# Sixteen key transfers replaced by four strided ones, and a new order for the last pair, in a pipelined transformer kernel in float32

## The chip, the cores and the metric

The kernel runs on one core of a Trainium2 chip. The core has a tensor engine (PE) that writes to PSUM, a vector engine (DVE), a scalar engine (ACT), GpSimd (POOL) and a queue engine (SP) that issues DMA transfers; the five run their own instruction streams and meet at semaphores. The metric is the device time of one launch in microseconds, as a median of several runs.

## What is computed

Sixteen sequences (`x`, 16 x 128 x 128) with a context each (120 x 128) go through two layers, all in float32. Layer 0 attends to the context, feeds a router with three experts and a gate, and adds the result. Layer 1 is windowed self-attention (16 heads of 8 channels, windows of 64, rolled by 32), cross-attention that keeps only the 16 largest of 120 scores of each head, and a SwiGLU MLP with 512 hidden channels. Each part is modulated by a condition vector. The parts that the change touches:

```python
qkv = h @ w_qkv + b_qkv
scores = jnp.einsum('bnqhd,bnkhd->bnhqk', q, k) / jnp.sqrt(jnp.float32(D))   # windows, D = 8, H = 16
...
scores = jnp.einsum('bqhd,bkhd->bhqk', q, k) / jnp.sqrt(jnp.float32(D))      # cross-attention
top_s, top_i = jax.lax.top_k(scores, TOPK)
attn = jax.nn.softmax(top_s, axis=-1)
...
return jax.nn.silu(a) * b @ w_m2 + b_m2
```

## The kernel before

The work is done for pairs of sequences, eight pairs in all (`PAIRS`). It is a software pipeline of four stages (`DEPTH = 4`), written out by hand: `iterations(body)` calls the `body` of each engine for i = 0 to 10, with `live`, the stages that have a pair in this iteration. Stage 0 (pair i) loads, normalises and scores the prototypes. Stage 1 (pair i1 = i-1) is the router, the experts, the gate and the window projections and scores. Stage 2 (pair i2 = i-2) is the window attention, its output, and the cross scores with the first part of the top-16. Stage 3 (pair i3 = i-3) is the rest of the top-16, the cross output and the MLP. Iterations 3 to 7 are full; in iteration 8 stage 0 is missing, in 9 stages 0 and 1, and iteration 10 has only stage 3 of the last pair. Iteration n has its window scores at 48.9, 96.3, 147.8, 198.0, 248.0, 301.8, 352.3 and 402.6 us for n = 1 to 8.

Every engine works its instructions in the order of its `body`, so an instruction that waits holds back all behind it. The order between engines is set by semaphores alone.

Heads. To score all heads with few matrix products, keys are spread into a block form: in `kbd1` and `kbdc` the four heads of a group of 32 channels lie in four columns blocks, and everything else is zero. A head owns 8 adjacent partitions. `spread` (L345) on SP copies them with one DMA for each of the 16 heads, for the window keys (k1T to kbd1) and for the cross keys (kcT to kbdc). For pair 0 ACT writes kbd1 itself with four masked activations (`hm`, `kb1`, L983). PE's `window_scores` (L1354) waits for the DMAs and then writes four banks; DVE's `window_shift` (L755) takes the maximum of each (L759) and subtracts it (L761); between the first and the second DVE makes the reciprocal of the prototype softmax (`prototypes_sum`, L734), which POOL's `prototypes_norm` (L457) needs.

Top-16. `top16` (L674) on DVE is 16 instructions of about 0.27 us and 8 short loads for a chunk of four heads; eight chunks (b, c) for each pair, five of them in stage 2 and three in stage 3. POOL subtracts the largest score (`shift`, L471; `shift_top` for the 16 kept ones), ACT makes the exponentials (`exps`, `exps_top`), POOL masks (`keep_top`, L490), PE transposes (`probs_T`, L1299), ACT copies to pcT (`pcT_copy`, L920), PE multiplies with the values (`cross_values`), ACT copies (`oc_copy`), POOL divides, and the output product, its gate (`gated`, y2T), transposes (`turned`) and DVE's `x_after_cross` (L789) follow. The MLP: `swiglu_in` writes a chunk to a PSUM bank of `M1_BANK` (two banks in turn), ACT makes sa and u, POOL multiplies (L469), PE's second product needs all four chunks, and y3T, its transposes and `x_after_swiglu` (x4, L794) end the pair. `probs_T` has two banks in turn too (`PCT_BANK`, 6 and 7).

`keep_busy` (L1240) are products whose result nobody reads. At the start the weights come over three queues; `fold_T` (L1245), `fold` and `fold_values` combine some of them; bias rows are transposed to columns (`bias_columns`, `cols`).

## Time and profile before

| | us |
|---|---|
| median of 3 runs | 496.33 |
| lowest and highest | 495.48, 496.70 |
| profiled execution: its own time | 491.92 |
| profiled execution: span, first to last instruction | 490.1 |
| busy in it: PE, DVE, ACT, POOL | 418.2, 372.8, 332.1, 268.2 |

The profiled execution is one more execution of the same program. All times inside the kernel, given as points on the span or as durations, are of this one. In the rows, "x16" is a count; a bracket at the end of a row is the time that the engine stood idle before the operation, and what released it. "L348" is a line of the kernel; SPq are issues on the DMA queue of SP. The granted clock of PE is 1.00 at 2.4 GHz and 0.50 at 1.2 GHz.

### The profile page before, as it was taken

What the parts mean: (1) busy time and instruction counts of PE and PEld (TensorE: products, weight loads), DVE (VectorE), ACT (ScalarE), POOL (GpSimd) and SP (SyncE); (2) the same over time, 40 slices, a digit from 0 to 9 for tenths busy, and PEclk for the clock granted to TensorE, in tenths of its full rate; (3) what the DMA queues carried; (4) which work ended last, traced back from release to release, by engine and by line L of the source; (5) the groups of instructions that cost most, each with busy time, mean ns of one, the idle gap of its engine ahead of it and who ended that gap; (6) DMA issues with size and microseconds to landing.
All of it is one profiled execution on the core that took longest, in us unless ns stands there. A gap on an engine that the chain in (4) does not pass through costs nothing.

```text
span 490.1 us, 12265 instructions
## 1 busy us (share of the span) xinstructions
PE 418.2 (85%) x3814; PEld 310.8 (63%) x3814; DVE 372.8 (76%) x1982; ACT 332.1 (68%) x785; POOL 268.2 (55%) x436
## 2 busy tenths in 40 slices
PE   8997799679988999799978998999789976686565
PEld 7796585458656965586556756785668555534443
DVE  2431548889999999989996899889999888789610
ACT  2344664567697868887885867887878685466434
POOL 6303114364776477737772676557664675547732
PEclk9998899579998999999999998999999988797699
DMA  8300001000100110011001000101010001100000
GB/s 237 114 1 22 14 9 34 22 25 9 32 11 22 37 32 10 22 36 32 11 22 37 24 13 23 40 9 29 22 43 11 3 24 31 33 0 2 22 1 11
DMA packets 21034, 13.87 MB, mean 28 GB/s; under 512 B 6100, under 2 KB 20490, under 8 KB 20970
## 3 DMA queue, kind: packets, MB, share of 16 engines
q1 hardware_dynamic: 18370, 9.67, 7.3%
q0 software_dynamic: 592, 2.03, 1.3%
q10 hardware_dynamic: 2008, 1.38, 1.0%
q8 instruction: 31, 0.51, 0.4%
q14 instruction: 33, 0.27, 0.2%
HBM read 6.06 MB, written 1.05 MB: 15 GB/s over the span
## 4 chain that ended last, share of the span: by engine, by line
PE 50%; SPq 13%; DVE 11%; issue 10%; ACT 6%; POOL 5%; DMA 3%; POOLq 0%; ACTq 0%; DVEq 0%
PE ps L1232 38%; SPq L348 13%; PE ps L1235 12%; DMA kbd<-k1T 3%; DVE m L759 2%; DVE d L761 2%; ACT p1T L952 1%; DVE S L682 1%; DVE Sb L689 1%; POOL E_ L476 1%; POOL z L452 1%; DVE top L679 1%; ACT d L1073 1%; DVE top L685 1%; POOL ln L449 1%
## 5 line engine op out<-in xcount | busy, mean ns | idle before, releaser
L495 POOL TENSOR_TENSOR E_<-E_,Sb 128x480 f32<-128x480 f32 x64 | 76.9, 1207 | 49.0 <-ACT E_ L933 49.0
L476 POOL TENSOR_TENSOR E_<-S,top 128x480 f32<-128x480 f32 x64 | 63.8, 998 | 21.5 <-DVE top L679 21.5
L689 DVE MATCH_REPLACE8 Sb<-top,S 128x120 f32<-128x120 f32 x256 | 65.7, 269 | 0.0
L682 DVE MATCH_REPLACE8 S<-top,S 128x120 f32<-128x120 f32 x256 | 65.6, 269 | 0.0
L679 DVE MAX8 top<-S 128x8 f32<-128x120 f32 x256 | 52.8, 269 | 4.0 <-ACT S L975 4.0
L685 DVE MAX8 top<-S 128x8 f32<-128x120 f32 x256 | 53.2, 271 | 0.0
L1232 PE MATMUL ps<-kbdc,qcT 32*128 32x480 f32 x128 | 49.7, 615 | 2.6 <-ACT S L975 1.5
L1235 PE MATMUL ps<-ident,E_ 128*120 128x128 f32 (+1 forms) x262 | 42.7, 303 | 7.1 <-DVE x L794 5.2
L1235 PEld LDWEIGHTS ps<-ident,E_ 128*120 128x120 f32 (+1 forms) x262 | 33.1, 151 | 21.1 <-ACT pcT L928 12.4
L933 ACT ACTIVATE E_<-E_ 128x480 f32<-128x480 f32 x64 | 38.2, 609 | 8.3 <-POOL E_ L476 8.2
L928 ACT COPY pcT<-ps 120x512 f32<-120x512 f32 x64 | 36.6, 586 | 7.6 <-PE ps L1235 7.4
L975 ACT ACTIVATE S<-ps 128x480 f32<-128x480 f32 x64 | 36.2, 587 | 5.4 <-PE ps L1232 5.4
L446 POOL TENSOR_SCALAR ln<-mv 128x2 f32<-128x2 f32 x32 | 7.2, 224 | 59.6 <-DVE mv L671 57.9
L1232 PE MATMUL ps<-h3T,wm 128*128 128x256 f32 x128 | 32.6, 400 | 5.2 <-ACT u L967 3.1
L947 ACT ACTIVATE hT<-ps,modm 128x128 f32<-128x128 f32 x96 | 27.4, 367 | 14.1 <-PE ps L1232 14.1
L469 POOL TENSOR_TENSOR u<-u,sa 128x256 f32<-128x256 f32 x32 | 22.9, 726 | 20.2 <-ACT u L967 19.5
L1232 PEld LDWEIGHTS ps<-h3T,wm 128*128 128x128 f32 x128 | 24.4, 198 | 12.0 <-ACT sa L961 6.1
L1232 PE MATMUL ps<-ident 128*128 128x128 f32 x204 | 28.9, 299 | 1.5 <-POOL ident L418 1.5
L1232 PE MATMUL ps<-nxT,ew 128*128 128x256 f32 x96 | 29.5, 389 | 0.0
L1232 PEld LDWEIGHTS ps<-ident 128*128 128x128 f32 x204 | 27.4, 214 | 3.0 <-POOL ident L418 1.5
L1232 PE MATMUL ps<-evT,ew 128*128 128x256 f32 x96 | 28.8, 380 | 0.5 <-issue 0.5
L759 DVE TENSOR_REDUCE m<-ps 128x8 f32<-128x512 f32 x32 | 21.8, 681 | 8.6 <-PE ps L1232 8.6
(228 smaller groups left out, 1023.3 us busy)
## 6 DMA issues: line engine op xcount, KB each, us to landing
kbdc<-kcT SPq DMA_DIRECT2D x128, 7.5 KB
kbd<-k1T SPq DMA_DIRECT2D x112, 8.0 KB
ew<-in_L_xcond_e_w ACTq DMA_DIRECT2D x1, 1152.0 KB
xM<-xA SPq DMA_DIRECT2D x8, 128.0 KB, 2.1
xB<-xM SPq DMA_DIRECT2D x8, 128.0 KB
c<-in_ctx SPq DMA_DIRECT2D x8, 120.0 KB, 2.2
vcM<-vcA SPq DMA_DIRECT2D x8, 120.0 KB, 3.1
vcB<-vcM SPq DMA_DIRECT2D x8, 120.0 KB, 2.5
```

Source lines behind the costliest of these rows:

```text
L348: sp.dma_start(dst[D * h:D * h + D, :, h % 4, :], src[D * h:D * h + D, :, :]).then_inc(moved, 16)
L476: g.tensor_tensor(E_[:, b, h:h + 4, :], S[:, b, h:h + 4, :], top[:, b, h:h + 4, 0:1].to_broadcast([L, 4, LC]), ALU.subtract) \
L495: g.tensor_tensor(E_[:, b, h:h + 4, :], E_[:, b, h:h + 4, :], Sb[:, b, h:h + 4, :], ALU.mult) \
L679: v.max(top[:, b, h, 0:8], S[:, b, h, :]).then_inc(max1_ok, 1)
L682: v.match_replace(S1[:, h % 4, :], top[:, b, h, 0:8], S[:, b, h, :], GONE).then_inc(rep1_ok, 1)
L685: v.max(top[:, b, h, 8:16], S1[:, h % 4, :]).then_inc(max2_ok, 1)
L689: v.match_replace(Sb[:, b, h, :], top[:, b, h, 8:16], S1[:, h % 4, :], GONE).then_inc(rep2_ok, 1)
L928: a.copy(pcT[:, 4 * c:4 * c + 4, :], bank(PCT_BANK[t], LC).rearrange("p (h t) -> p h t", h=4)) \
L933: a.activation(E_[:, b, 4 * c:4 * c + 4, :], E_[:, b, 4 * c:4 * c + 4, :], ACT.Exp).then_inc(E_ok, 1)
L975: a.mul(S[:, b, 4 * c:4 * c + 4, :], bank(SC_BANK[t], L, 0, 4 * LC) .rearrange("p (h k) -> p h k", k=LC), SC1).then_inc(S_ok, 1)
L1232: return t_.matmul(o, l, r, start=start, stop=stop)
L1235: return t_.transpose(o, x, ident[0:x.shape[0], 0:x.shape[0]])
```

## The change

Query and key channels are permuted inside each group of 32, so that head j of the group sits on partitions j, j+4, j+8 and so on. Four DMAs of 32 partitions with step 4 then spread the keys. The permuted weights are made once at the start: four raw matrices are loaded into scratch (`wraw`, inside Sb) and copied by POOL (`interleave`); the bias rows are permuted by DVE, transposed by PE (`mixed_columns`, into bank 5) and copied to `colm`; `fold_T`, which writes banks 4 and 5, waits for this copy. Scores do not change, since queries and keys are permuted alike.

In all iterations: y2 is gated on ACT before the window keys, and its transposes on PE stand before cross score 5; five idle products become two (`keep_busy`); on DVE the statistics of x1 stand before the second softmax sum, and x4 before the fourth window maximum.

In iteration 9: POOL shifts chunks 3 and 4 earlier, and ACT makes the exponentials of chunks 2 and 3 before it modulates h3T. For the last pair (iteration 10): `probs_T` and `swiglu_in` have banks of their own and lose waits, POOL's order has the shifts before the masks and the shift of the 16 kept scores last, ACT makes exponential 3 before it copies ocu, a Silu with no reader loads its table before h3T, and the second MLP product waits chunk by chunk.

```diff
+        LAST = PAIRS - 1
+
+        def pct_bank(j, t):
+
+            return [0, 1, 2, 3, 4, 5, 0, 1][t] if j == LAST else PCT_BANK[t]
+
+        def m1_bank(j, c):
+            return [0, 1, 2, 3][c] if j == LAST else M1_BANK[c]
+
...
             def spread(dst, src, moved):
 
-                for h in range(NH):
-                    sp.dma_start(dst[D * h:D * h + D, :, h % 4, :], src[D * h:D * h + D, :, :]).then_inc(moved, 16)
+                for n in range(4):
+                    sp.dma_start(dst[n:C:4, :, n, :], src[n:C:4, :, :]).then_inc(moved, 16)
...
-                for dst, src in ((wada[:, :, :], I["L1_xcond_w_ada"].rearrange("p (k n) -> p k n", n=C)),
+                for dst, src in ((wraw[:, 0:2, :], I["L1_xcond_w_qkv"][:, 0:2 * C].rearrange("p (k n) -> p k n", n=C)),
...
-                                 (wqkv[:, :, :], I["L1_xcond_w_qkv"].rearrange("p (k n) -> p k n", n=C)),
+                                 (wqkv[:, 2, :], I["L1_xcond_w_qkv"][:, 2 * C:3 * C]),
...
+            def interleave():
+                pool.wait_ge(w_far, 16 * N_FAR)
+                pool.wait_ge(w_mix, 32)
+                for n, dst in enumerate((wqkv[:, 0, :], wqkv[:, 1, :], wq[:, :], wkv[:, 0, :])):
+                    g.tensor_copy(mixed(dst), by_head(wraw[:, n, :])).then_inc(half_ok, 1)
...
                     if live == range(2):
+                        interleave()
                         zeros()
...
-                if 3 in live:
+                if 3 in live and i3 == LAST:
+                    shift(i3, 1, 2)
+                    keep_top(i3, 1, 1)
+                    widen(i3, 0)
+                elif 3 in live:
                     keep_top(i3, 1, 1)
                     widen(i3, 0)
                     shift(i3, 1, 2)
                 if 2 in live:
                     pool.wait_ge(pe_z2, after(i2 - 1, 1))
...
+                if 3 in live and i3 == LAST:
+                    shift(i3, 1, 3)
+                    keep_top(i3, 1, 2)
+                    divide(i3, 0)
+                    keep_top(i3, 1, 3)
+                    shift_top(i3, 1)
+                elif 3 in live:
...
                 if 2 in live:
                     keep_top(i2, 0, 1)
                     shift(i2, 0, 2)
+                    if live == range(2, DEPTH):
+                        shift(i2, 0, 3)
                 if 3 in live:
                     swiglu(i3, 0)
                     swiglu(i3, 1)
                 if 2 in live:
-                    shift(i2, 0, 3)
+                    if live != range(2, DEPTH):
+                        shift(i2, 0, 3)
+                    else:
+                        shift(i2, 1, 0)
                     shift_top(i2, 0)
...
             def bias_columns():
                 dve.wait_ge(su_pe, 1)
                 v.tensor_copy(cols[:, :], bank(3, C, 0, n_rows)).then_inc(su_dve, 1)
-                dve.wait_ge(su_dve, 1)
-                dve.wait_ge(hm_ok, 1)
-                v.tensor_scalar(kb1[:, :], hm[:, :], col("b_qkv", 1), None, ALU.mult).then_inc(hm_ok, 1)
+                dve.wait_ge(w_rows, 16 * N_ROW_LOADS)
+                v.tensor_copy(mixed(rowm[:, :]), by_head(rowt[:, :])).then_inc(hm_ok, 1)
+
+            def mixed_columns():
+                dve.wait_ge(fw_pe, 4)
+                v.tensor_copy(colm[:, :], bank(5, C, 400, 400 + n_rows)).then_inc(hm_ok, 1)
+                dve.wait_ge(hm_ok, 3)
+                v.tensor_scalar(kb1[:, :], hm[:, :], mixed_col("b_qkv", 1), None, ALU.mult).then_inc(hm_ok, 1)
...
                     experts(i1, 0)
                     experts(i1, 1)
                     residual(i1)
+                if 1 in live:
+                    stats(x1_ok, st1_ok, mv1_ok, x1, st1, mv1, i1)
                 if 3 in live:
                     softmax_sum(i3, 1)
-                if 1 in live:
-                    stats(x1_ok, st1_ok, mv1_ok, x1, st1, mv1, i1)
...
                 if 1 in live:
                     window_shift(i1, 1)
                     window_shift(i1, 2)
-                    window_shift(i1, 3)
                 if 3 in live and live != range(2, DEPTH):
                     x_after_swiglu(i3)
+                if 1 in live:
+                    window_shift(i1, 3)
...
-                if 3 in live:
+                if 3 in live and i3 < LAST:
                     oc_copy(i3, 0)
                     exps(i3, 1, 3)
+                elif 3 in live:
+                    exps(i3, 1, 3)
+                    oc_copy(i3, 0)
...
-                if 1 in live:
-                    window_keys(i1)
                 if 3 in live:
                     act.wait_ge(modb_ok, after(i3, 1))
                     act.wait_ge(pe_y2, after(i3, 1))
                     gated(2, y2T_ok, y2T, 6, of_back)
+                if 1 in live:
+                    window_keys(i1)
...
+                if live == range(3, DEPTH):
+                    a.activation(scond[:, :], cols[:, rows["cond"]:rows["cond"] + NB], ACT.Silu)
+                if live == range(2, DEPTH):
+                    exps(i2, 0, 2)
+                    exps(i2, 0, 3)
...
-                    exps(i2, 0, 2)
-                    exps(i2, 0, 3)
+                    if live != range(2, DEPTH):
+                        exps(i2, 0, 2)
+                        exps(i2, 0, 3)
                     exps_top(i2, 0)
...
             def fold_T():
                 pe.wait_ge(w_fold, 32)
+                pe.wait_ge(hm_ok, 3)
...
-                if t == 0:
+                if j == LAST:
+                    if t > 5:
+                        pe.wait_ge(pcT_ok, after(j, 8, t - 5))
+                elif t == 0:
                     pe.wait_ge(x4_ok, after(j - 1, 1))
...
-                    keep_busy(2, 14 if live == range(2) else 5)
+                    keep_busy(2, 14 if live == range(2) else 2)
...
@@ -1645,11 +1718,12 @@
                 if 1 in live:
                     if live == range(2):
                         pe.wait_ge(mods_ok, N_MODS)
+                        pe.wait_ge(half_ok, 6)
                     window_qk(i1)
+                if 3 in live:
+                    turned(7, y2T, y2T_ok, i3).then_inc(pe_y2t, 1)
                 if 2 in live:
                     cross_scores(i2, 5)
-                if 3 in live:
-                    turned(7, y2T, y2T_ok, i3).then_inc(pe_y2t, 1)
...
                 if 3 in live:
                     pe.wait_ge(x3_ok, after(i3, 1))
                     pe.wait_ge(h3T_ok, after(i3, 2))
-                    swiglu_in(0)
-                    pe.wait_ge(h3T_ok, after(i3, 2))
-                    swiglu_in(1)
-                if 3 in live:
-                    pe.wait_ge(sa_ok, after(i3, 4, 1))
-                    pe.wait_ge(ub_ok, after(i3, 4, 1))
-                    swiglu_in(2)
-                    pe.wait_ge(sa_ok, after(i3, 4, 2))
-                    pe.wait_ge(ub_ok, after(i3, 4, 2))
-                    swiglu_in(3)
+                    if i3 == LAST:
+                        pe.wait_ge(pcT_ok, after(i3, 8))
+                    swiglu_in(i3, 0)
+                    swiglu_in(i3, 1)
+                if 3 in live:
+                    if i3 < LAST:
+                        pe.wait_ge(sa_ok, after(i3, 4, 1))
+                        pe.wait_ge(ub_ok, after(i3, 4, 1))
+                    swiglu_in(i3, 2)
+                    if i3 < LAST:
+                        pe.wait_ge(sa_ok, after(i3, 4, 2))
+                        pe.wait_ge(ub_ok, after(i3, 4, 2))
+                    swiglu_in(i3, 3)
...
-                    pe.wait_ge(u_ok, after(i3, 4))
                     for c in range(HID // C):
+                        pe.wait_ge(u_ok, after(i3, 4, c + 1 if i3 == LAST else 4))
                         r = mm(bank(7, C, 0, TP), wm2[:, c, :], u[:, c, :], c == 0, c == HID // C - 1)
```

## Rows read from the trace of the kernel before

**Rows 1.** Page, first line of the profiled execution

```profile
span 490.1 us, 12265 instructions
```

**Rows 2.** Windows view: stretch, length, busy us of each engine, granted clock, DMA share, GB/s

```profile
184.90:234.60 49.70, 45.65 (x454) 33.80 (x452) 45.86 (x244) 40.75 (x98) 32.45 (x53) 1.00 0.09 25
```

**Rows 3.** Chain of waits around the keys of iteration 4: start, us, what

```profile
184.42 0.48 ACT k1T L987
...
195.97 1.86 DMA kbd<-k1T
```

**Rows 4.** Timeline of the DMA queue of SP: start, us, engine, line, operation

```profile
175.44 0.34 SPq L314 DMA_DIRECT2D x<-in_x  x1
...
176.85 0.86 SPq L368 DMA_DIRECT2D vcB<-vcM  x1
184.92 11.74 SPq L348 DMA_DIRECT2D kbd<-k1T  x16
```

**Rows 5.** Timeline of PE and of POOL about the window scores of iteration 4

```profile
197.97 1.52 PE L1232 MATMUL ps<-kbd,q1T 32*64 32x256 f32 x32 [1.30 <-DMA kbd<-k1T]
...
197.20 1.41 POOL L469 TENSOR_TENSOR u<-u,sa 128x256 f32<-128x256 f32 x2
200.65 0.59 POOL L457 TENSOR_TENSOR P0n<-P,r 128x240 f32<-128x240 f32 x1 [2.04 <-DVE r L734]
```

**Rows 6.** Waits of DVE, whole span: us in total, times, longest

```profile
DVE m L759 <- PE ps L1232: 8.6, 8, 2.7
DVE x L789 <- issue: 4.9, 6, 1.4
```

**Rows 7.** Timeline of PE, transposes of y2 in iteration 5

```profile
234.99 0.66 PE L1235 MATMUL ps<-ident,y2T 128*128 128x128 f32 x2
```

**Rows 8.** Timeline of DVE: idle time before the operation in brackets

```profile
50.07 0.69 DVE L759 TENSOR_REDUCE m<-ps 128x8 f32<-128x512 f32 x1 [0.41 <-PE ps L1232]
...
235.74 0.42 DVE L789 TENSOR_TENSOR x<-ps,xB 128x256 f32<-128x256 f32 x1 [0.71 <-issue]
...
403.70 0.69 DVE L759 TENSOR_REDUCE m<-ps 128x8 f32<-128x512 f32 x1 [1.94 <-PE ps L1232]
```

**Rows 9.** Timeline of PE at x4 (iteration 4), of DVE in iteration 9

```profile
204.92 0.65 PE L1235 MATMUL ps<-ident,E_ 128*120 128x128 f32 x4 [1.09 <-DVE x L794]
...
415.61 1.76 DVE L766 RECIPROCAL r<-ps 128x256 f32<-128x256 f32 x1 [1.94 <-PE ps L1232]
```

**Rows 10.** Start-up: timelines of PE, DVE and POOL

```profile
17.52 0.82 PE L1235 MATMUL ps<-ident,E_ 128*128 128x128 f32 x6
...
18.18 0.28 DVE L631 COPY gw<-ps 128x128 f32<-128x128 f32 x1
...
32.18 0.19 POOL L513 COPY modi<-modall 128x4 f32<-128x4 f32 x1 [13.37 <-DVE modall L611]
```

**Rows 11.** Drain: timelines of ACT, POOL, DVE and PE, and one group of lines

```profile
442.38 0.81 ACT L911 ACTIVATE h3T<-ps,modb 128x128 f32<-128x128 f32 x2 [1.83 <-PE ps L1235]
478.02 1.28 ACT L961 ACT_TABLE_LOAD   x1
...
442.87 1.00 POOL L476 TENSOR_TENSOR E_<-S,top 128x480 f32<-128x480 f32 x1
...
462.67 0.27 DVE L689 MATCH_REPLACE8 Sb<-top,S 128x120 f32<-128x120 f32 x1
...
468.73 1.08 PE L1232 MATMUL ps<-pcT,vbdc 120*32 120x128 f32 x32 [0.68 <-ACT pcT L928]
484.00 1.99 PE L1232 MATMUL ps<-u,wm 128*128 128x256 f32 x8 [1.73 <-POOL u L469]
...
L928 ACT COPY pcT<-ps 120x512 f32<-120x512 f32 x64 | 36.6, 586 | 7.6 <-PE ps L1235 7.4
```

**Rows 12.** Windows view of 300 to 304 us; timeline of PE at 264 us

```profile
300.00:304.00 4.00, 2.19 (x33) 1.59 (x34) 2.83 (x11) 3.90 (x10) 1.80 (x3) 0.88 0.16 47
...
264.55 0.32 PE L1232 MATMUL ps<-p1T,ones 128*32 128x64 f32 x7 [1.67 <-issue]
```

More of the change, by code:

```diff
@@ L587, in body @@
                     keep_top(i2, 0, 3)
-                    shift(i2, 1, 0)
+                    if live != range(2, DEPTH):
+                        shift(i2, 1, 0)
             iterations(body)
@@ L985, in window_keys @@
                     return
-                act.wait_ge(kbd1_in, after(w - 2, 16 * NH))
-                a.activation(k1T[:, :, :], two(bank(1, C, TP, 2 * TP)), ACT.Identity, bias=col("b_qkv", 1)) \
+                act.wait_ge(kbd1_in, after(w - 2, 64))
+                a.activation(k1T[:, :, :], two(bank(1, C, TP, 2 * TP)), ACT.Identity, bias=mixed_col("b_qkv", 1)) \
                     .then_inc(k1T_ok, 1)
@@ L992, in window_queries @@
                 act.wait_ge(pe_S1, after(w - 1, 4))
-                a.activation(q1T[:, :, :], two(bank(1, C, 0, TP)), ACT.Identity, bias=col("b_qkv", 0)) \
+                a.activation(q1T[:, :, :], two(bank(1, C, 0, TP)), ACT.Identity, bias=mixed_col("b_qkv", 0)) \
                     .then_inc(q1T_ok, 1)
@@ L997, in cross_keys @@
                 act.wait_ge(pe_ckv, after(w, 1))
-                act.wait_ge(kbdc_in, after(w - 1, 16 * NH))
-                a.activation(kcT[:, :, :], two(bank(3, C, 0, 2 * LC)), ACT.Identity, bias=col("b_kv", 0)) \
+                act.wait_ge(kbdc_in, after(w - 1, 64))
+                a.activation(kcT[:, :, :], two(bank(3, C, 0, 2 * LC)), ACT.Identity, bias=mixed_col("b_kv", 0)) \
                     .then_inc(kcT_ok, 1)
@@ L1076, in queries_copy @@
                 act.wait_ge(pe_qc, after(w, 1))
-                a.activation(qcT[:, :, :], two(bank(3, C, 0, TP)), ACT.Identity, bias=col("b_q")) \
+                a.activation(qcT[:, :, :], two(bank(3, C, 0, TP)), ACT.Identity, bias=mixed_col("b_q")) \
                     .then_inc(qcT_ok, 1)
@@ L1216, in body @@
                 if 2 in live:
-                    exps(i2, 0, 2)
-                    exps(i2, 0, 3)
+                    if live != range(2, DEPTH):
+                        exps(i2, 0, 2)
+                        exps(i2, 0, 3)
                     exps_top(i2, 0)
```

46 lines of the change are left out of this document (31 added, 15 removed).

## Prediction

> **What bounds the kernel now.** I read the time of the profiled execution first: 490.1 us of span [rows 1]. Then the busy time per stretch: one full iteration of the software pipeline (all four stages live) lasts 49.7 us, and in it the vector engine (DVE) works 45.86 and the tensor engine (PE) 45.65 [rows 2]. Two engines are full at once and neither is full alone, so what matters is the few waits on the loop between them, not a share of busy time. The reader should look for this loop. PE works without a hole from the router of pair i-1 to the first cross scores; DVE then works through the top-16 searches nearly without a hole to the window maxima; from there the work goes back to PE through the vector engine's first reciprocal, GpSimd (POOL) and ScalarE (ACT).
>
> The chain of waits then names the odd piece: behind the window keys (k1T) come sixteen DMA issues, the landing of the last, 1.86 us, and only then the window scores on PE [rows 3]. The DMA queue's timeline gives 11.74 us for the sixteen issues [rows 4]. That is long, but it mostly runs beside other work: PE stands only 1.30 us in front of the scores [rows 5]. The price of the key spread is therefore what DVE loses behind it, and the waits of DVE grouped by line give it: line 759 waits 8.6 us in 8 times for the window scores, and line 789 waits 4.9 us in 6 times for the transposed y2 [rows 6]. (The second is booked under "issue"; the PE transposes of y2 end 0.1 us before DVE starts, so I read it as PE [rows 7, 8].)
>
> **The change part by part.**
>
> *Four transfers for sixteen.* The channels of query and key are interleaved so that head h sits on every fourth partition. An issue of the old kind costs 0.69 us. No row shows a transfer over every fourth partition. Nearest from below: an input load of 96 partitions, 0.34 us; from above: the copy of 120 partitions inside SBUF, 0.86 us [rows 4]. If the cost went by partitions (32 for 8) it would be 2.9 us each, 11.7 in all and no gain; the 0.34 us for 96 partitions speaks against that. I take 0.73, so 2.9 us for four, and the keys are there some 9 us earlier; even at 1.5 us each they come before PE asks. The wait of line 759 goes, but for the one of pair 0 (0.41 us, ACT writes that block itself [rows 8]): 8.6 - 0.4 = 8.2 us. The largest are 2.7 us in iteration 2 [rows 6] and 1.94 us in iteration 8 [rows 8]; the other five are full iterations. The spread of the cross keys shrinks alike, but it is read an iteration later: nothing. What SP issues behind it (the copies xM, xB, vcM, the store) moves earlier: nothing waits for it.
>
> *What is late next there.* The scores would start 1.3 us earlier, end at 198.2, and PE then needs the product u, which POOL ends at 198.6 [rows 5]: PE keeps some 0.4 us of its wait. DVE does not depend on that: its first reciprocal comes right behind the first maximum, and POOL waits 2.04 us for just this reciprocal [rows 5]. So POOL, then ACT's exponentials, then the router's transposes move with DVE and the loop shortens by the full wait.
>
> *y2 transposed before cross scores 5; y2 gated before the window keys.* The transposes stand at 234.99 [rows 7], behind a cross score of 1 us and behind ACT doing the keys first; both go from in front of them, so y2T is there about 1 us earlier and DVE's 0.7 us is gone (up to 1.4 in iteration 8): 4.9 us in 6 iterations [rows 6]. Cost: the keys issue behind two short ACT operations, covered by the 9 us above.
>
> *x4 ahead of the fourth window maximum; statistics of x1 ahead of the softmax sum; three of five filler products removed.* Each opens room elsewhere: x4 comes 1.3 us earlier, but PE, which waits 1.09 us for it [rows 9], then meets ACT's exponentials, which are paced by POOL. In full iterations I count nothing. New wait: if x4's transposes are late, the fourth maximum stands behind it; its consumer has about 1.5 us of room. In iteration 9 there is no such pacing, DVE itself waits 1.94 us at line 766 [rows 9], and I count 1.0 us gain (0 to 1.9). The statistics fill a hole before the sum, but the next search waits for the scores anyway: 0. The fillers run while ACT still copies: 0.
>
> *Start-up.* The transposes of e_w2 start at 17.52 and now wait until DVE has copied the mixed bias columns. DVE ends its last fold copy at 18.46 [rows 10], then one copy and the way to PE: start at about 18.8 or 18.6 to 19.1. From here PE has no hole for 15 us, so 1.1 us loss (0.6 to 1.6). The interleaving copies of four weights on POOL (each between 0.3 and 1 us) lie in its 13.37 us without work before line 513 [rows 10]; POOL's longer DMA list too. Without that cover they would cost up to 4 us.
>
> *Drain, iterations 9 and 10.* Exponentials first is a loss at its place: ACT is to do exps of chunks 2 and 3 before h3T. Their input comes from POOL: chunk 2 ends at 443.87, chunk 3 a microsecond later, and with 0.6 us for the last exponential h3T starts at 445.4 where it starts at 442.38 [rows 11]. The MLP of pair 6 moves 3.0 us, and DVE stands 3 us more in front of x4, with the last two searches behind it. For the last pair the new order on POOL also puts the top-16 shift behind the last masking. I work forward: the last search ends at 462.9 now [rows 11] and then at about 466, masking 1.2, shift 0.6, its exponential 0.4, and four pcT copies of 0.59 behind it on ACT [rows 11]: about 470.6 for the cross product that starts at 468.73 now: +1.9 us (0 to +3, since the own PSUM banks and ocu behind the exponentials take waits away). At the end the table is loaded before h3T: the load of 1.28 us ends at 479.30, but the first chunk's product is not there until some 1 us behind h3T's end at 478.0, so 479.1: -0.2. The second MLP product takes 1.99 us behind u [rows 11]; with a wait for each chunk only its last quarter stays behind: -1.5. Drain in all: +0.2, taken as 0 (-3 to +2).
>
> The Trainium skill (ScalarE: Activation LUTs, What ACT_TABLE_LOAD costs) adds to such a load a drain of about 1.38 us, 2.66 in all. The row has the load start 0.01 us behind its neighbour and the next operation follow at once, so here it is 1.28; by the page the drain stage would be 1.4 us better than my sum.
>
> *Sum.* +1.1 - 8.2 - 4.9 - 1.0 + 0 = -13.0 us. 490.1 - 13.0 = 477.1 of span; the profiled execution's own time is 491.92, 1.8 more: 478.9. The median shown is 496.33, 4.4 above that execution; the same distance gives **483.3 us**.
>
> **The rivals.**
>
> *Partly covered.* The waits reappear: DVE stands for scores, for x4's transposes or at the router's maximum instead, because PE is as full as DVE [rows 2]. For it: 0.4 us of u is already visible. Against: either engine would still have 2 us free in an iteration of 48 us. If half of the 14.1 us comes back: gain 6, 490 us. An issue price by partitions ends near there too, since only 4.9 + 1.0 - 1.1 stay.
>
> *More than the waits.* After the key wait the clock falls: 0.88 at 300 to 304 us in a stretch where PE is busy 2.19 of 4 us [rows 12]. Without the hole PE may keep full clock. A clock of 0.88 for 4 us costs PE 0.5 us; with the slow tail behind it I take 0.6 in each of seven iterations: 4 us more, 479 us. [...]
>
> *Fetch holes.* Once PE stops for 1.67 us with no partner named ("issue"), in the middle of back-to-back products and while SP's copies move [rows 12]. The copies now come 9 to 18 us earlier and may meet such a stop elsewhere; each costs 1.7 us: within the first two cases. The skill (Runtime: NRT & Kernel Launch, Instruction fetch mechanics) calls the refill mostly hidden; if this is one, the row disagrees.
>
> *Slower.* Three fillers fewer in each iteration, and PE's waits moved: if the clock stood at half of full speed for 6 us of PE's work in each of the seven iterations with window keys, PE would work 3 us more, 48.65; with some 2 us of waits left the iteration lasts 50.7 against 49.7 [rows 2]: +7, with the start-up +8: 504 us. It decides from about 4 us at the low level in each iteration. Against it: the hole that goes (1.3 us) is larger than what three fillers fill, and they ran back to back with other products.
>
> **How the numbers follow.** A measurement of this kernel can tell about 0.3% (1.5 us) from no change. Forecast (480.5 to 487 us) 0.53; partly covered (487 to 494.8) 0.24; more than the waits (under 480.5) 0.12; no change that can be told 0.04; slower 0.07. The range that holds it 8 times in 10 reaches into both neighbours: 478.5 to 490.5. Faster 0.89, same 0.04, slower 0.07.
>
> **What would show it.** Four issues per spread, together near 3 us; line 759's waits near 0.4 in total, line 789's near 0; full iterations at 48.3 to 48.6 us; e_w2's transposes at about 18.8; h3T of iteration 9 some 3 us later against x3 than before. Wrong would be: DVE's busy share in full iterations staying at 92%, new waits of DVE at lines 794 or 739, or a granted clock below 0.95 there.

## The result, and the profile after

The changed kernel took 477.69 us (median of 4 executions, 470.82 to 479.28), the kernel before 496.51 beside it (495.48 to 499.26): ratio 0.957, 95% interval 0.946 to 0.968. Forecast were 483.3 us and a range of 478.5 to 490.5, so the sign was right and the time lies 0.8 us below the range. Two later measurements of the same two programs gave 479.94 and 479.20 us against 495.66 and 494.00 (ratios 0.973, 0.963 to 0.984, and 0.973, 0.967 to 0.978). The gain is thus 15 to 19 us where 13.0 were forecast.

The page of the changed kernel's profiled execution (479.28 us): the span, and the busy tenths and the granted clock of 40 slices (DVE and the clock).

```profile
span 476.9 us, 12005 instructions
...
DVE  2505334999899989998999899989979999698710
...
PEclk9699989888999999999999999999999999676879
```

From the slice that begins at 119 us to that of 393 us every digit of the clock is 9 (90% or more); the windows below show 1.00. Against the 490.1 us of [rows 1] the span is 13.2 us shorter, and 13.0 was my sum. That is partly luck, as the stretches show. I cut the span at the key spreads of iterations 3 and 8 and at x3 of pair 6:

| stretch | before | after | difference | forecast |
|---|---|---|---|---|
| start to the key spread of iteration 3 | 134.8 | 137.7 | +2.9 | -1.6 |
| five full iterations, 3 to 7 | 254.2 | 240.6 | -13.6 | -7.1 |
| key spread of iteration 8 to x3 of pair 6 | 49.1 | 45.4 | -3.7 | -4.3 |
| x3 of pair 6 to the end | 52.1 | 53.2 | +1.1 | +0.2 |

(The forecast column sorts my terms and adds up to -12.8, since the sum took the +0.2 of the drain as 0: +1.1 and the 2.7 at iteration 2 are in the first; 3.6 of the wait for the keys and 3.5 of the wait for y2T in the second; the rest of both and the 1.0 in iteration 9 in the third.)

The windows of the five iterations, from key spread to key spread; columns: stretch, length, busy us of PE, PE's weight loads, DVE, ACT and POOL, granted clock, DMA share, GB/s.

```profile
137.67:185.42 47.75, 44.51 (x447) 32.59 (x447) 45.43 (x245) 40.72 (x98) 32.38 (x53) 1.00 0.09 26
185.42:233.17 47.75, 44.52 (x447) 32.60 (x447) 45.42 (x245) 40.70 (x98) 32.39 (x53) 1.00 0.09 26
233.17:280.92 47.75, 44.52 (x447) 32.61 (x447) 45.41 (x245) 40.71 (x98) 32.37 (x53) 1.00 0.09 26
280.92:328.67 47.75, 44.50 (x447) 32.58 (x447) 45.42 (x245) 40.70 (x98) 32.36 (x53) 1.00 0.09 26
328.67:378.27 49.60, 44.80 (x447) 32.72 (x447) 45.47 (x246) 40.70 (x98) 31.21 (x48) 1.00 0.07 20
```

Before, the quiet iteration was 49.7 us [rows 2], but most were longer. Three of them in the same view:

```profile
134.76:184.92 50.16, 47.05 (x454) 35.14 (x452) 45.89 (x244) 40.55 (x98) 32.43 (x53) 0.97 0.09 25
...
234.60:288.11 53.51, 47.44 (x454) 34.65 (x452) 45.87 (x244) 40.72 (x98) 32.45 (x53) 0.97 0.09 23
288.11:338.88 50.77, 47.01 (x454) 35.04 (x452) 45.84 (x244) 40.55 (x98) 32.42 (x53) 0.97 0.09 25
```

The reader should see two different gains. The quiet iteration went from 49.67 to 47.75 us, five times 1.9 us. And the lengthening above the quiet one (5.8 us over five iterations before) went to 1.85 us, all of it in the last, where PE once stops for 1.56 us without a partner.

The key spread and DVE's wait at the scores (line 813, line 759 before) after the change, against [rows 4] and [rows 6]:

```profile
185.42 2.65 SPq L373 DMA_DIRECT2D kbd<-k1T  x4
188.17 0.55 SPq L398 DMA_DIRECT2D xM<-xA  x1
191.51 2.52 SPq L373 DMA_DIRECT2D kbdc<-kcT  x4
...
DVE m L813 <- PE ps L1297: 0.4, 1, 0.4
```

Four issues take 2.65 us, 0.66 each (forecast 0.73), and of 8.6 us of waits the 0.4 of pair 0 are left.

### The profile page after: what moved, and what is told of

It is laid out like the page before. It is cut to its first block, busy times and chain, and to the rows that moved or that the text cites. A ratio compares the mean times of both kernels' runs of the same rounds, so it can differ in the third digit from the quotient of the medians.

```text
span 476.9 us, 12005 instructions
## 1 busy us (share of the span) xinstructions
PE 409.8 (86%) x3773; PEld 301.8 (63%) x3773; DVE 373.4 (78%) x1984; ACT 332.2 (70%) x786; POOL 269.7 (57%) x441
## 4 chain that ended last, share of the span: by engine, by line
PE 46%; issue 15%; POOL 14%; ACT 13%; DVE 9%; DMA 1%; POOLq 0%; ACTq 0%; SPq 0%; DVEq 0%
PE ps L1297 36%; PE ps L1300 11%; POOL E_ L527 3%; POOL u L501 3%; POOL E_ L508 3%; ACT p1T L1008 2%; DVE Sb L743 2%; DVE S L736 2%; POOL ln L481 1%; ACT E_ L989 1%; DVE top L733 1%; ACT pcT L984 1%; DVE top L739 1%; POOL z L484 1%; ACT d L1129 1%
## 5 line engine op out<-in xcount | busy, mean ns | idle before, releaser
L1297 PE MATMUL ps<-kbdc,qcT 32*128 32x480 f32 x128 | 45.9, 621 | 2.4 <-ACT S L1031 1.5
L989 ACT ACTIVATE E_<-E_ 128x480 f32<-128x480 f32 x64 | 37.9, 603 | 13.6 <-POOL E_ L508 13.5
L1300 PE MATMUL ps<-ident,E_ 128*120 128x128 f32 (+1 forms) x262 | 39.9, 291 | 1.1 <-POOL E_ L527 0.9
L1300 PEld LDWEIGHTS ps<-ident,E_ 128*120 128x120 f32 (+1 forms) x262 | 31.6, 146 | 14.2 <-ACT pcT L984 10.1
L1297 PE MATMUL ps<-h3T,wm 128*128 128x256 f32 x128 | 33.6, 412 | 8.0 <-ACT h3T L967 4.0
L1297 PEld LDWEIGHTS ps<-h3T,wm 128*128 128x128 f32 x128 | 25.7, 207 | 14.7 <-issue 5.7
L1297 PE MATMUL ps<-ident 128*128 128x128 f32 x162 | 26.5, 324 | 1.5 <-POOL ident L443 1.5
L1297 PEld LDWEIGHTS ps<-ident 128*128 128x128 f32 x162 | 24.8, 237 | 3.2 <-issue 1.7
L1297 PE MATMUL ps<-pcT,vbdc 120*32 120x128 f32 x512 | 19.0, 294 | 7.6 <-ACT pcT L984 7.6
```

The source lines that it names most:

```text
L989: a.activation(E_[:, b, 4 * c:4 * c + 4, :], E_[:, b, 4 * c:4 * c + 4, :], ACT.Exp).then_inc(E_ok, 1)
L1297: return t_.matmul(o, l, r, start=start, stop=stop)
L1300: return t_.transpose(o, x, ident[0:x.shape[0], 0:x.shape[0]])
```

## The experiments

All are compared by three measures: the quiet (shortest) full iteration, which repeats within 0.05 us from one profile to the next; the sum of the five; and the time.

**The same programs again, and the holes of the start-up.** The fill is `keep_busy(5, 6)` ahead of `bias_columns()` and `keep_busy(5, 5)` ahead of `prototypes_T(i)` on PE, in the first iteration alone.

> The changed kernel once more. Its four times were 470.8 and three of 477.7 to 479.3. My theory: it has two start-ups. In the profiled execution (479.3 us) the granted clock is 0.50 from 15 to 25 us, behind a PE hole of 1.19 us (bias rows late) and one of 0.87, and the transposes of e_w2 start at 21.3 instead of the 18.8 I had predicted; in the fast execution (470.8) the clock should stay at 1.00 there. Expected: times fall into two groups some 5 to 7 us apart. Rival (one start-up, the spread has another cause, such as a hole later on): a profile with a time near 471 us that shows the same 0.50 from 15 to 25 us.

> The kernel before once more. Its profiled execution took 491.9 us with the clock at 1.00 from 9 to 26 us, the others 495.5 to 496.7. If the same start-up gamble explains this, the slower executions have the clock at 0.50 for some 5 to 10 us near 15 to 25 us and a profile near 496 us shows it. Rival: the 4.4 us lie elsewhere (a dip later in the loop), and a profile near 496 us has the start-up of 491.9.

> The changed kernel with 6 filler products on PE ahead of the wait for the bias rows and 5 ahead of the transposes of P0n, so that both start-up holes (1.19 and 0.87 us) are filled. If these holes let the clock fall: the clock at 1.00 from 9 to 26 us in every execution, the transposes of e_w2 near 18.8 to 19.5 us, and all times near 471 to 472 us. Rival: the clock falls for another reason, or the time is set elsewhere: two groups of times as before, 471 and 478 us.

> The kernel before with the same 11 filler products. If the start-up holes are the cause of its 4.4 us between the profiled execution and the median: all times near 492 us (ratio about 0.991). Rival: still near 496 us.

Measured: 479.94 (476.95 to 483.87), 497.64 (492.32 to 501.36), 480.99 (476.78 to 482.14) and 495.10 us (489.04 to 499.92), beside 495.66 for the kernel before (488.77 to 499.86 in 23 executions). So there are no two groups of times; one program varies over 11 us. But the start-up does have forms with and without a fall of the clock. The windows of PE in the profiled execution of the changed kernel (columns: length, busy, clock, DMA share, GB/s), and behind them its transposition of the bias rows and of e_w2:

```profile
13.00:14.00 1.00, 1.00 (x12) 1.00 0.96 364
14.00:15.00 1.00, 0.99 (x10) 0.89 1.04 340
15.00:16.00 1.00, 0.15 (x1) 0.50 1.12 379
...
24.00:25.00 1.00, 1.00 (x3) 0.50 0.00 0
25.00:26.00 1.00, 1.00 (x6) 0.99 0.00 0
...
12.47 0.26 PE L1300 MATMUL ps<-ident,rowt 53*128 53x53 f32 x1 [1.19 <-DMA rowt<-in_L_xcond_e_b]
...
21.30 1.52 PE L1300 MATMUL ps<-ident,E_ 128*128 128x128 f32 x6 [0.16 <-DVE colm L670]
```

From 15 to 25 us PE runs at the lower of its two levels (1.2 GHz), behind holes of 1.19 and 0.87 us. The kernel before had the upper one throughout this stretch, but in e2 its clock was 0.50 from 15 to 22 us, PE waited 1.26 us for its bias rows, and e_w2's transposes came at 20.88 instead of 17.52 [rows 10]. So both kernels have executions with such a fall and without. Falls of 10 us there stand in three profiles only (the profiled execution, e1, e7), all of kernels with the mixed columns; whether the change makes them likelier is not shown. In e3, with the holes filled, the fall was absent (e_w2 at 19.89), in e4 there was one of 3.4 us in spite of the fill. And e3's time is no better: its clock falls at 33 us instead, and the 8 us between the first key spreads (83.1 in e3, 91.2 in the profiled execution) shrink to 3.9 at the next. My expectation of 471 to 472 us failed.

**One part alone, and one part undone.** e5 is the kernel before with the interleaving and four transfers only. e6, e7 and e8 undo one part of the changed kernel; their edits:

```diff
# e6, in spread(); waits for 256 instead of 64
-                for n in range(4):
-                    sp.dma_start(dst[n:C:4, :, n, :], src[n:C:4, :, :]).then_inc(moved, 16)
+                for n in range(4):
+                    for q in range(0, C, 32):
+                        sp.dma_start(dst[q + n:q + 32:4, :, n, :], src[q + n:q + 32:4, :, :]).then_inc(moved, 16)
# e7, PE; on ACT gated(2, ...) likewise goes behind window_keys(i1)
-                if 3 in live:
-                    turned(7, y2T, y2T_ok, i3).then_inc(pe_y2t, 1)
                 if 2 in live:
                     cross_scores(i2, 5)
+                if 3 in live:
+                    turned(7, y2T, y2T_ok, i3).then_inc(pe_y2t, 1)
# e8
-                    keep_busy(2, 14 if live == range(2) else 2)
+                    keep_busy(2, 14 if live == range(2) else 5)
```

> The kernel before with only the interleaving and the four transfers; all orders, the filler products and the drain are the old ones. The shortest full iteration of the kernel before lasts 49.7 us, that of the changed kernel 47.8; my sum had 48.3 (0.7 from the wait for the keys, 0.7 from the wait for y2T). If the transfers give their waits and no more: shortest full iterations near 49.0 us, wait for y2T still 0.7 in each, and the longer ones (50.8 and 53.5 before) stay. Rival (the hole in front of the scores also let the clock fall): shortest near 48.5, and the long iterations shrink to within 0.5 us of the shortest, but for one with a hole of PE that has no partner; time near 484 to 486 us.

> The changed kernel with each of the four transfers cut into four of 8 partitions, so sixteen issues again (about 11 us). It restores the late keys and keeps all else. If the late keys are the cause of the dips: PE waits 1 to 2 us for them in each full iteration, the shortest lasts 48.5 us or more, some last over 50, the granted clock falls below 0.9 behind the wait, and the time is 8 to 12 us above the changed kernel. Rival (the other edits bring most of it): full iterations stay at 47.8 to 48.3, and the time rises by 3 us or less.

> The changed kernel with the transposes of y2 behind cross score 5 again and the gating of y2 behind the window keys on ACT. My term: DVE waits 0.7 us for y2T again in each full iteration: 48.5 instead of 47.8, 4.9 us in all over 6 iterations. Rival (with the keys early, this wait is swallowed by another): 47.8 to 48.0.

> The changed kernel with five filler products instead of two ahead of the cross values of the second batch. My term was 0: full iterations stay at 47.8. Rival (that PE is the second full engine and the fillers delay ACT or the transposes behind them): up to 0.33 us more in each full iteration (3 products of 0.11), 48.1, which would explain most of the 0.5 us by which the full iteration is shorter than my 48.3.

e11 puts `x_after_swiglu(i3)` behind `window_shift(i1, 3)` and `stats(x1_ok, ...)` behind `softmax_sum(i3, 1)` on DVE again:

> The changed kernel with x4 behind the fourth window maximum and the statistics of x1 behind the softmax sum, as before. My terms were 0 in full iterations and 1.0 us in iteration 9. So: full iterations stay at 47.8 us and the stretch from the last key spread to the end is 1 us longer. Rival (DVE's order is part of the 0.5 us that my full iteration was too long): 48.0 to 48.3 us.

| run | quiet iteration | five iterations | us (ratio to before, 95%) |
|---|---|---|---|
| before | 49.68 | 254.2 | |
| e5, transfers alone | 49.12 | 249.3 | 487.8 (0.983, 0.972 to 0.993) |
| e6, sixteen issues | 48.93 | 247.4 | 488.8 (0.990, 0.985 to 0.994) |
| e7, old place of y2 | 48.48 | 245.0 | 483.7 (0.969, 0.957 to 0.980) |
| e8, five fillers | 48.15 | 240.8 | 478.5 (0.967, 0.959 to 0.975) |
| e11, old order on DVE | 48.04 | 244.2 | 480.2 (0.969, 0.960 to 0.978) |
| changed | 47.75 | 240.6 | 477.7 to 479.9 |

Transfers alone give 0.55 us in the quiet iteration. Against the 47.77 us of e1 (the four profiles of the changed kernel have 47.74 to 47.78), undoing y2's place costs 0.71, the fillers 0.38, DVE's order 0.27. That is 1.91 in all, the size of the step from 49.67 to 47.75. It is not a proof that the parts simply add up: the first is taken from the old kernel and the others from the new one, and undoing the transfers in the new one (e6) costs 1.15. Expected of e7 were 0.7; the zeros for the fillers and for DVE's order fell. (The 244.2 of e11 hold two stops of PE without a partner, 1.59 and 1.84 us.) In e6 the late keys cost twice what e5 gained; y2T now goes ahead of them on ACT. Its waits, whole span, us, times, longest:

```profile
PE ps L1298 <- DMA kbd<-k1T: 14.3, 7, 2.3
...
DVE m L814 <- PE ps L1298: 12.6, 8, 3.1
```

The row that I had named for y2, DVE's wait in front of `x_after_cross`, comes back in e7 with half of the 0.7 us (2.7 us in 6 times, not 4.9):

```profile
239.28 0.42 DVE L843 TENSOR_TENSOR x<-ps,xB 128x256 f32<-128x256 f32 x1 [0.34 <-issue]
```

The reason of the fillers is plain in the timeline of PE in front of the cross values (`pcT,vbdc`), first e8 with five, then the changed kernel with two:

```profile
225.54 1.28 PE L1297 MATMUL ps<-ident 128*128 128x128 f32 x10
226.75 1.08 PE L1297 MATMUL ps<-pcT,vbdc 120*32 120x128 f32 x32
```

```profile
227.74 0.61 PE L1297 MATMUL ps<-ident 128*128 128x128 f32 x4
228.58 1.08 PE L1297 MATMUL ps<-pcT,vbdc 120*32 120x128 f32 x32 [0.23 <-ACT pcT L984]
```

Five fillers are ten instructions, 1.28 us, and the product comes 1.21 us behind their start without a wait; with two it comes 0.84 us behind, when ACT's copy is there. The difference, 0.37 us, is what an iteration pays. For DVE's order one row is PE's wait for x4 in e11, which stands at 1.09 us in [rows 9] and is gone in the changed kernel (e11 undoes the place of the statistics too, and which of the two is worth the 0.27 us is not shown):

```profile
247.71 0.65 PE L1299 MATMUL ps<-ident,E_ 128*120 128x128 f32 x4 [1.29 <-DVE x L848]
```

**Does the hole in front of the scores let the clock fall?** In the kernel before, e9 and e13 set fillers ahead of the wait for the keys:

```diff
                     pe.wait_ge(vcA_ok, after(w, 1))
+                    if w > 0:
+                        keep_busy(S1_BANK[0], 11)      # e13: 5
```

> The kernel before with 11 filler products on PE ahead of its wait for the window keys, from pair 1 on: the wait of DVE stays, the hole of PE (1.29 us) is filled. In the profiles so far the clock falls to 0.50 for 3 to 5 us some 13.5 us behind the key spread in kernels with late keys, and iterations of 50.2 to 53.5 us stand beside one of 49.7. If the hole brings the fall: no 0.50 some 13 to 20 us behind the spreads, long iterations shrink to 49.7 to 50.0, the five full iterations take some 249 to 250 us instead of 253 to 254. Rival (the fall comes with the lateness of the loop, not with the hole): the falls stay, 253 to 254 us.

> The kernel before with 5 instead of 11 filler products ahead of the wait for the window keys. The run with 11 showed one product to be two instructions of 0.12 us each: 11 took 2.63 us, twice the hole of 1.29 us, and DVE then waited 17.7 us at the scores instead of 8.6. Five take 1.28 us and fit the hole. If the hole brings the fall of the clock: no 0.50 some 13 to 20 us behind the spreads; full iterations of 49.7 to 50.0 us, 249 to 250 us for five. Rival (the fall comes with something else): falls at that place stay and the five full iterations take 253 to 254 us.

e9 took 507.0 us (498.5 to 511.3) beside 495.0: eleven fillers are 2.63 us, twice the hole, and the scores come late. The timeline of PE, then DVE's waits at the scores:

```profile
207.30 2.63 PE L1232 MATMUL ps<-ident 128*128 128x128 f32 x22
209.86 1.35 PE L1232 MATMUL ps<-kbd,q1T 32*64 32x256 f32 x32
...
DVE m L759 <- PE ps L1232: 17.7, 8, 3.8
```

I had sized them by a price per instruction, and a float32 product is two. In e13 five fillers fit: PE's wait for the keys shrinks from 12.6 to 2.6 us. But DVE's wait there grows from 8.6 to 11.1 us, the five iterations take 254.1 us, the time is 497.5 beside 495.1 (ratio 1.011, 1.000 to 1.021), and the clock still falls in three of them; windows of PE in e13, the first of the three, whose key spread is at 139.78:

```profile
142.00:144.00 2.00, 2.00 (x9) 1.00 0.05 11
144.00:146.00 2.00, 1.40 (x9) 0.68 0.07 16
146.00:148.00 2.00, 2.00 (x16) 0.50 0.06 12
148.00:150.00 2.00, 2.00 (x10) 0.97 0.04 9
```

These three falls begin 3 to 5 us behind the key spread, ahead of the hole that was filled. Behind it, where the profile of before has three (15, 15 and 21 us behind the spread), none is left. But e2 and e4, with no filler there, have none at 15 us either, so e13 does not tell whether the filled hole would have let the clock fall. What it shows is that filling this hole brings no time.

The other runs tell more, by the place of the falls behind the key spread. With late keys and the new place of y2 (e6) they begin 13 to 15 us behind it, in 4 of 5 full iterations, right after PE's wait for the keys; windows of PE, with the key spread at 233.49:

```profile
244.00:246.00 2.00, 0.52 (x5) 1.00 0.05 12
246.00:248.00 2.00, 1.15 (x21) 0.76 0.24 77
248.00:250.00 2.00, 2.00 (x24) 0.50 0.04 12
```

With early keys and the old place of y2 they begin 3 to 5 us behind it, in 5 of 5 (e5) and 3 of 5 (e7). Such early falls stand in 22 of the 35 full iterations of the seven profiles with the old place of y2, and in none of the 65 of the others. Undoing the fillers (e8) or DVE's order (e11) brings no fall in a full iteration. So two of the four parts keep the clock up in the loop, the early keys and the place of y2, and either of them alone does not. In e5, e6 and e7, which have no stop of PE without a partner in these iterations, the lengthening above the quiet iteration is 3.7, 2.8 and 2.6 us. Over all profiles there is a split by length too: in the eight whose quiet iteration is 48.4 us or more, the clock goes to 0.50 in 31 of 40 full iterations, in the twelve with 48.2 or less in 1 of 60 (in e12, behind a hole of 2.1 us). Why these two edits do it stays open: holes of PE of 0.6 and 0.7 us stand in each full iteration of the changed kernel too, and its stops of 1.4 to 1.8 us brought no fall there.

**The drain.**

> The changed kernel with the old order of iteration 9 on ACT and POOL (h3T ahead of the exponentials of chunks 2 and 3); the last pair keeps its edits. My step: exponentials first costs 3.0 us at h3T, and 3 us in front of x4 and the last two searches. Then from x3 of pair 6 h3T comes 4.4 us later instead of 7.4, x4 16.8 instead of 20.0, and the kernel gains 1.5 to 3 us. Rival (the last pair waits for its exponentials instead, so the 3 us were hidden): the end does not move.

> The changed kernel with the whole drain as before: old order in iteration 9, old PSUM banks and orders of the last pair, one wait for all four chunks of u, table loaded at its first use. My terms: +3.0 for the order, +1.9 for the shift behind the last masking, -0.2 for the table, -1.5 for the chunk waits, in all near 0, so the time would be that of the changed kernel within 1 us, with x3 to x4 of the last pair 1.7 us longer (14.1 for 12.4). Rival: the banks and orders of the last pair are worth more than my -0 to -3, and undoing them costs 2 us or more.

e10 is the changed kernel with the edits of `live == range(2, DEPTH)` taken out on ACT and POOL:

```diff
-                if live == range(2, DEPTH):
-                    exps(i2, 0, 2)
-                    exps(i2, 0, 3)
                 if 3 in live:
                     act.wait_ge(modb_ok, after(i3, 1))
...
-                    if live != range(2, DEPTH):
-                        exps(i2, 0, 2)
-                        exps(i2, 0, 3)
+                    exps(i2, 0, 2)
+                    exps(i2, 0, 3)
                     exps_top(i2, 0)
```

e10 took 472.0 us (470.7 to 473.8; ratio 0.952, 0.946 to 0.959), e12 476.3 (474.9 to 477.6; 0.960, 0.953 to 0.967). The rows are x3 and x4 of pair 6 and of pair 7 on DVE, and in the first fence h3T on ACT between them; the changed kernel first, then the kernel of e10 (timed again as e18):

```profile
423.66 0.41 DVE L843 TENSOR_TENSOR x<-ps,xB 128x256 f32<-128x256 f32 x1
...
431.04 0.79 ACT L967 ACTIVATE h3T<-ps,modb 128x128 f32<-128x128 f32 x2
...
443.66 0.42 DVE L848 TENSOR_TENSOR x<-ps,x 128x256 f32<-128x256 f32 x1 [4.84 <-PE ps L1300]
...
461.60 0.42 DVE L843 TENSOR_TENSOR x<-ps,xB 128x256 f32<-128x256 f32 x1 [6.34 <-PE ps L1300]
...
474.01 0.42 DVE L848 TENSOR_TENSOR x<-ps,x 128x256 f32<-128x256 f32 x1 [11.19 <-PE ps L1300]
```

```profile
420.74 0.42 DVE L837 TENSOR_TENSOR x<-ps,xB 128x256 f32<-128x256 f32 x1
437.49 0.42 DVE L842 TENSOR_TENSOR x<-ps,x 128x256 f32<-128x256 f32 x1 [1.57 <-PE ps L1290]
...
455.98 0.42 DVE L837 TENSOR_TENSOR x<-ps,xB 128x256 f32<-128x256 f32 x1 [6.34 <-PE ps L1290]
468.44 0.42 DVE L842 TENSOR_TENSOR x<-ps,x 128x256 f32<-128x256 f32 x1 [11.23 <-PE ps L1290]
```

x4 of pair 6 follows x3 20.0 us later with the exponentials first, and 16.8 us later with the old order, as before (18.3 in e14 and e16, whose clock falls differ). From x3 of pair 6 to the end, the changed order takes 53.2 us (54.1 to 54.3 in e1, e3, e7, e8, e11 and e17), e10, e15 and e18 50.6 to 50.7 (e14 and e16 52.9), and the whole old drain 52.1 (before, e2, e12, e13) to 54.8 (e4, e5). Profiles with the same order differ by 1 to 3 us, with falls of the clock at other places in the drain, so the values of one order overlap with those of another. Taken between 53.2 or 54.2, 50.6 and 52.1 us, the exponentials first cost 2.6 to 3.6 us, the edits of the last pair bring 1.5, and the drain as changed is 1 to 2 us worse than the old one.

**The start-up term, and the last two fillers.** e14 is e10 with `mixed_columns()` ahead of `fold_values()` on PE and DVE, e16 adds fillers at the two holes, e15 is e10 with `keep_busy(2, ... else 0)`.

> The kernel of e10 (old order in iteration 9) with the mixed bias columns transposed and copied ahead of the folded values instead of behind them, so that the transposes of e_w2 need not wait. The start-up term was +1.1 us, and the wait stood at 0.76 us in an execution with the clock at full. Expected: this wait gone, the transposes of e_w2 5.8 to 6.2 us behind the transposition of the bias rows (5.8 before, 6.5 with the wait), and 0.5 to 0.8 us less in all where the clock does the same; the start-up of single executions differs by more than that. Rival (the fold copies, 0.2 us later on DVE, take over the wait): 0 to 0.3 us.

> The kernel of e10 with no filler product ahead of the cross values instead of two. With five the cross values start 0.38 us later than with two, and that is what a full iteration then costs more; with two PE already waits 0.23 us behind them for ACT's copy of pcT. So by this reading the last two give nothing: full iterations stay at 47.8 us, PE's wait there grows from 0.23 to about 0.8 us. Rival (PE's work counts wherever it lies): 47.3 us. Second rival (the hole lets the clock fall): some full iterations over 48.5 us with a granted clock of 0.50 behind that place.

> The kernel of e14 with 4 filler products ahead of the wait for the bias rows (0.96 us for a hole of 0.5 to 1.5) and 3 ahead of the transposes of P0n (0.72 us for a hole of 0.87). If these holes decide whether the clock falls between 14 and 25 us: no 0.50 there, and the times lie 2 to 5 us below those of e14 where that one falls, the median near 468 us. Rival (the fall is not decided there): no difference between the two that the rounds can tell.

In e14 and e16 PE goes into e_w2's transposes without a wait (it is 0.76 us in e15, which has the old place), in e16 6.2 us behind the bias rows. The time of e14, 474.3 us (470.2 to 475.5), can't be told from e10's. In e16 the clock stays at full to 53 us and then falls at 54 and at 78. It took 476.5 us (476.2 to 478.0) where 468 had been expected: the fall at the start is not what decides. Here are e15's row of that wait, and of its cross values:

```profile
19.08 0.84 PE L1290 MATMUL ps<-ident,E_ 128*128 128x128 f32 x6 [0.76 <-DVE colm L664]
...
226.75 1.08 PE L1287 MATMUL ps<-pcT,vbdc 120*32 120x128 f32 x32 [0.77 <-ACT pcT L978]
```

Without fillers PE waits 0.77 us for ACT's copy and the quiet iteration stays at 47.83: a filler costs only where it ends later than the copy. The time was 475.4 us (473.9 to 481.8).

**The best version beside the changed kernel.**

> The changed kernel, to stand beside the kernel of e10 on one chip in the same rounds. Expected from its executions so far (470.8 to 483.9): a median of 476 to 480 us.

> The kernel of e10 (changed kernel with the old order in iteration 9) once more, beside the changed kernel. From x3 of pair 6 to the end it took 50.7 us against 53.2. If that difference holds: a median 2.5 to 3 us below that of the changed kernel in the same rounds. Rival (the 5.7 us between 472.0 and 477.7 were mostly luck of the start-up and the clock, and the order is worth nothing): medians within 1 us.

In the same rounds: changed 479.2 us (474.6 to 480.9; ratio 0.973, 0.967 to 0.978), with the old order in iteration 9 474.2 (467.7 to 475.6; ratio 0.957, 0.949 to 0.965). It beats both kernels, by 5.0 and 19.8 us. Of the 5.0 (2.5 to 3 had been expected) the drain in the two profiles explains 3.7 (54.3 for 50.6); the rest is not explained.

## Why the prediction was right or wrong, step by step

**The sum of the full iterations, and the execution that hid it: the step that failed.** My sum gave the five full iterations 7.1 us, and they gained 13.6. Of the 6.5 us too few, 2.5 lie in the quiet iteration (1.92 us for 1.42), where two terms that I had put at 0 measure 0.38 and 0.27 us. The other 4.0 are the lengthened iterations, for which the sum had no term. Then I carried the 4.4 us between the profiled execution and the median over to the changed kernel, which gives the median the gain of that sum and no more. The changed kernel's profiled execution came out as summed (476.9 us of span for 477.1), by luck: its slow start-up lay 4.5 us above my terms and its end 1.5 us, and this hid how much the loop had gained. It stood 1.6 us above its own median, not 4.4 below. The execution of before that I read was a fortunate one: full clock in the start-up, 134.8 us at the key spread of iteration 3 where e2 has 139.2. The range missed a time 0.8 us below it, and two of the three medians measured lie inside, so that the miss of the range is itself within what executions differ by; the size of the loop's gain is not.

**Key transfers: right.** 0.66 us an issue for 0.73 (an old issue is 0.73 us too, 11.74 for 16 in [rows 4], not the 0.69 that I wrote); 8.2 us of waits at the scores gone. In the quiet iteration DVE had waited 0.5 us there, and e5 gives 0.55.

**y2: right in size.** 0.7 us forecast, 0.71 by e7. But DVE's wait at that place, which was my mechanism, is only 0.34 us in e7; the rest stands in none of the waits of DVE that grew.

**Three filler products: the first mis-sized term, 0 for 0.38 us an iteration.** "The fillers run while ACT still copies" was not looked up. In the timeline of before the cross values follow the fillers with no idle time of PE, so the copy was already there. Over six iterations this is 2.3 us.

**Order on DVE: the second, 0 for 0.27 us an iteration (1.6 us).** I let PE's wait of 1.09 us for x4 be replaced in full by ACT's exponentials. If the 0.27 us are all x4's, a quarter of it was real. In iteration 9 I had counted 1.0 us more; e11 does not tell that from the clock's falls there.

**More than the waits: the rival that held beside the forecast.** I priced it at 4 us with 0.12. The lengthening of the full iterations shrank from 5.8 to 1.85 us, the 4 us in size. Its mechanism, that the late keys let the clock fall, held in half. e6 brings the late keys back, and with them falls right behind the wait; it met what had been expected of it if the keys were the cause (48.93 us, one iteration over 50, some 9 to 11 us more than the changed kernel). But the early keys alone (e5) leave a fall in every full iteration, at another place, and these go with the place of y2.

**Partly covered, and slower: not seen.** DVE's wait at line 733 for ACT's copy of the scores is 0.8 us in the full iteration (0.2 before), while its 0.7 us for the exponentials of the kept scores is gone; nothing came back at lines 794 and 739. Fewer fillers did not lower the clock in e15 either.

**Fetch holes: seen, and not tied to the change.** The stops of PE without a partner, most of them at p1T, are 1.0 to 2.1 us long and appear 0 to 3 times in an execution, at 68 and 355 us in the profiled one, at 69 and 357 in e1, at 204 in e17, which is the same program. Each lengthens its iteration by 1.3 to 2.1 us where the clock stays at full. No run shows what they are. If they are refills, the Trainium skill's "mostly hidden" (Runtime: NRT & Kernel Launch, Instruction fetch mechanics) is not what these rows show.

**Start-up.** The wait that I counted is there (0.75 to 0.76 us at full clock), and +1.1 us was fair: behind the transposition of the bias rows e_w2's come after 7.0 us in e17 and 5.8 before (both with full clock), 8.8 and 8.1 in the profiled execution and e2 (both with the fall). Between executions of like start-up the first row of the table is -1.0 us (e3 against before) and -1.5 (the profiled execution against e2), where my terms give -1.6; the +2.9 compares unlike ones.

**Drain.** The loss at h3T was forecast as 3.0 us and is 3.0 (7.4 us behind x3 for 4.4); x4 is 3.2 later. At the end the table and the chunk waits give 1.7 us, as summed: x3 to x4 of the last pair 12.4 for 14.1. The table alone gives 0.1: its load takes 1.28 us and the next operation follows within 0.02 us. The 2.66 us with a drain that the Trainium skill states (ScalarE: Activation LUTs, What ACT_TABLE_LOAD costs) do not show. The way of the 3 us through the last searches was fair as well: the last cross product starts 32.85 us behind x3 of pair 6 for 30.76, 2.1 us later where I had 1.9. What I had at nothing lies behind it. From its start to x3 of the last pair it is 5.09 us for 4.44 (5.09 in e18 too, 4.43 in e12), and 1.0 us more in e1, where the product runs at the low clock: x3 of the last pair comes 2.7 to 3.8 us later.

## What to carry to other kernels

A profiled execution is one draw: before a distance from it to the median is carried over, compare its start-up clock with a second execution. Iterations of a pipeline repeat within 0.05 us where nothing disturbs them, so the shortest one measures an edit of 0.3 us that no total time here could tell. The total can still hide or add a gain of its own, as the clock falls did, so look at the longer iterations too. Idle products are free only where a wait stands behind them; where the next operation starts at once, they are on the path. And an edit that is a loss at its place, by its own sum, should be tried undone.

## What had not been expected of the hardware

The granted clock falls to 0.50 for 3 to 7 us in 31 of 40 full iterations of kernels with a quiet iteration of 48.4 us and more, and in 1 of 60 of kernels where it is only 0.3 us and more shorter. Late keys put a fall 13 to 15 us behind the key spread (e6), the old place of y2 one 3 to 5 us behind it (e5, e7), though no hole of PE in full iterations of these three is longer than 2.4 us. A fall of 3.4 us can cost nothing (48.48 us with one at 241 to 245 us in e7, 48.49 without) or 0.9 us (49.41), one of 6.8 us costs 1.6 (50.12). One program, on one chip, varies over 11 us (488.8 to 499.9 in 23 executions). In the profiles, longer full iterations have such falls or stops of PE without a partner; the 23 executions themselves were not profiled.
